# Layer 0 as one block with counted semaphores, and a third of the C products on GpSimd

**Profiler page.** One profiled execution on the slowest core, in us unless ns is written; L12 is line 12 of the kernel. 1 busy time (PEld: TensorE's weight loads), 2 busy tenths in 40 slices (PEclk: granted clock), 3 DMA queues, 4 the chain that ended last, 5 costly groups with the idle time before them and its releaser, 6 DMA issues. The chain is left out here.

```text
span 1191.2 us, 12383 instructions; the slowest of 8 cores (1172.9 to 1191.2 us)
## 1 busy us (share of the span) xinstructions
PE 943.6 (79%) x4458; PEld 631.0 (53%) x4458; DVE 910.1 (76%) x1242; ACT 521.7 (44%) x1056; POOL 423.2 (36%) x235
## 2 busy tenths in 40 slices
PE   5375787876888787886775879997499689996998
PEld 2142344443344443433332554444399689996998
DVE  3499999999989989999985936774949993509533
ACT  3434536645635554645544325661254221113452
POOL 0354555666555637646721000001377700002100
PEclk9578698998888898997987868997699889998799
DMA  6333235332512222313401150211000000000001
GB/s 155 97 54 64 55 80 83 63 72 61 93 53 81 64 72 62 79 41 106 126 5 41 43 119 1 46 40 35 1 1 2 1 1 1 1 1 1 1 30 31
DMA packets 25038, 58.43 MB, mean 49 GB/s; under 512 B 4019, under 2 KB 10656, under 8 KB 24592
## 3 DMA queue, kind: packets, MB, share of 16 engines
q1 hardware_dynamic: 24978, 57.65, 21.3%
HBM read 52.04 MB, written 5.60 MB: 48 GB/s over the span
## 5 line engine op out<-in xcount | busy, mean ns | idle before, releaser
L802 POOL TENSOR_TENSOR arena<-delta_u,b_and_c 128x768 f32<-128x768 f32 x144 | 288.8, 2024 | 218.0 <-DMA b_and_c<-bc_scratch 177.7
L866 DVE TENSOR_TENSOR_SCAN arena<-psum,state,arena 128x384 f32<-128x384 f32 x288 | 274.9, 994 | 12.4 <-PEq L229 9.1
L918 PE MATMUL psum<-arena,ident 128*128 128x384 f32 x576 | 233.5, 539 | 48.3 <-DVE arena L872 48.1
L808 ACT ACTIVATE psum<-delta,A 128x384 f32<-128x384 f32 x288 | 165.3, 577 | 174.6 <-DVE arena L866 174.4
L872 DVE TENSOR_TENSOR arena<-arena,b_and_c 128x768 f32<-128x768 f32 x144 | 209.2, 1456 | 0.1
L918 PEld LDWEIGHTS psum<-arena,ident 128*128 128x128 f32 x576 | 113.2, 206 | 156.8 <-DVE arena L872 82.0
L2059 PE MATMUL psum<-arena,minus_weights 96*96 96x144 f32 x752 | 92.5, 286 | 0.7 <-ACT arena L1411 0.7
L2059 PEld LDWEIGHTS psum<-arena,minus_weights 96*96 96x96 f32 x752 | 92.2, 163 | 0.9 <-ACT arena L1411 0.9
L654 PE MATMUL psum<-conv_in,arena 128*128 128x384 f32 x144 | 56.3, 534 | 32.3 <-DVE u L737 23.3
L1346 POOL TENSOR_TENSOR arena<-arena,rows 96x1152 f32<-96x1152 f32 x8 | 21.4, 2673 | 162.2 <-DVE arena L1383 162.2
L1813 ACT ACTIVATE arena<-psum,fc1b 128x1104 f32<-128x1104 f32 (+1 forms) x50 | 59.2, 1184 | 45.0 <-PE psum L1777 45.0
(11 more groups left out here) (193 smaller groups left out, 1730.1 us busy)
## 6 DMA issues: line engine op xcount, KB each, us to landing
b_and_c<-bc_scratch SPq DMA_DIRECT2D x48, 768.0 KB, 7.3
transformed_weights<-in_wsed SPq DMA_DIRECT2D x1, 2304.0 KB, 12.5
arena<-in_x SPq DMA_DIRECT2D x1, 1728.0 KB, 14.7
spec_in_scratch<-arena SPq DMA_DIRECT2D x6, 288.0 KB, 3.5
out<-arena SPq DMA_DIRECT2D x6, 288.0 KB, 2.5
x_piece<-in_x SPq DMA_DIRECT2D x5, 324.0 KB, 7.8
arena<-spec_in_scratch SPq DMA_DIRECT2D x2, 612.0 KB, 8.4
m<-in_m SPq DMA_DIRECT2D x2, 576.0 KB
```

The costliest lines, as they stand in the source:

```text
L802: nc.gpsimd.tensor_tensor(k.hw[:, slot(of, n), :, :], of.du[:, m, :].unsqueeze(1).to_broadcast([128, 2, TT]), k.bc[:, bc_slot(of, p), 0, : ...
L808: nc.scalar.activation(decay_bank(i), of.delta[:, n % ND, :], ACT.Exp, scale=k.A[:, at:at + 1]).then_inc(sem, 1)
L866: nc.vector.tensor_tensor_scan(k.hw[:, slot(piece, n), sub, :], decay_bank(i), k.hw[:, slot(piece, n), sub, :], k.state[:, at:at + 1], ALU ...
L918: last = nc.tensor.matmul(piece.acc[m][:, 0:TT], k.t["ident"][:], k.hw[:, slot(piece, n), sub, :], start=p == 0 and sub == 0, stop=p == NS ...
```

**Starting point.**

- time before, median of 3: 1190.87 us (1190.59 to 1194.38)
- profiled execution, its time: 1193.21 us
- span of its slowest core: 1191.2 us (others from 1172.9 us)
- busy over the span: PE, DVE, ACT, POOL: 79%, 76%, 44%, 36%
- GpSimd inputs, L802: 144, 288.8 us in all
- VectorE scans, L866: 288, 274.9 us in all
- VectorE products with C, L872: 144, 209.2 us in all

**Computes.**

```python
xz = jnp.einsum('bhwc,oc->bhwo', x_hwc, in_proj_w)        # 192 -> 768
xin, z = jnp.split(xz, 2, axis=-1)
xact = _silu(conv3x3_depthwise(xin) + conv_b)
xp = jnp.einsum('bld,od->blo', x_flat, x_proj_w)          # dt_low, Bp, Cp
delta = jax.nn.softplus(dt_low @ dt_proj_w.T + dt_proj_b)
# per token t, channel d (384), state s (16):
#   h = exp(delta * A) * h + (delta * u) * B ;   y = sum_s h * C
y = _selective_scan(x_flat, delta, A, Bp, Cp, D_param)    # 2304 tokens
out = layernorm(y) * ln_g + ln_b
out = out * _silu(z)
fused = fuse_w @ (out_proj_w @ out) + fuse_b
return x + instance_norm(fused)
```

**Change tried.** All pieces of layer 0 up to the last one's scan are now one block. Semaphores that were taken afresh in each piece are now counted on: `mark` gives a piece its base in a counter that goes on, and `at(n)` adds to it. A window of the schedule (one piece) no longer ends in a barrier; explicit waits stand for what the barrier gave. The scan is a class with one numbering over all pieces. Per pair of states VectorE makes the scans of three channel groups and then two products with C; GpSimd makes the third product, then the three inputs of the next pair. The load of B and C of pair P+2 is issued in pair P. All due numbers are new.

```diff
+    def mark(self, name, increments):
+        if name not in self.counted:
+            self.counted[name] = self.sems(1)[0], 0
+        sem, base = self.counted[name]
+        self.counted[name] = sem, base + increments
+        return Signal(sem, base)
...
+BY_POOL = ND - 1
+STEPS = Dues(
+    load=(0.261, 0), first_load=(0.99, 0), first_decays=(0.964, 0), decays=(0.107, 0.286), scan=(0, 0.058),
+    times_c=(0.813, 0.108), pool_c=(0.04, 0), inputs=(0.161, 0), sum_0=(0, 0), sum_1=(0.107, 0),
+    sum_2=(0.278, 0))
...
-        for n in range(STEPS):
-            yield n / END
-            states(n)
-            yield (n + .5) / END
-            if n >= 1:
-                outputs(n - 1)
-        yield N / END
-        if STEPS:
-            outputs(N - 1)
+        def vector(dve):
+            for P in pairs:
+                for m in range(ND):
+                    n = ND * P + m
+                    yield (P % PAIRS + STEPS("scan", m)) / PAIRS
+                    if n == 0:
+                        dve.wait_ge(self.reset, 1)
+                    dve.wait_ge(self.inp, n + 1)
+                    for i in (2 * n, 2 * n + 1):
+                        dve.wait_ge(self.decay, i + 1)
+                        at = self.column(n, i % 2)
+                        states = self.hw(n)[:, i % 2, :]
+                        nc.vector.tensor_tensor_scan(states, self.decay_bank(i), states, k.state[:, at:at + 1],
+                                                     ALU.mult, ALU.add).then_inc(self.scanned, 1)
+                for m in range(BY_POOL):
+                    yield (P % PAIRS + STEPS("times_c", m)) / PAIRS
+                    self.outputs(dve, nc.vector, ND * P + m, self.times_c)
...
+            for P in pairs:
+                yield (P % PAIRS + STEPS("pool_c")) / PAIRS
+                if P:
+                    pool.wait_ge(self.times_c, BY_POOL * P)
+                    self.outputs(pool, nc.gpsimd, ND * P - 1, self.pool_c)
+                if P + 1 < ALL:
+                    for m in self.inputs(pool, P + 1):
+                        yield (P % PAIRS + STEPS("inputs", m)) / PAIRS
...
+    def load(self, sp, P):
+        if P >= BC:
+            sp.wait_ge(self.times_c, BY_POOL * (P - BC + 1))
+            sp.wait_ge(self.pool_c, P - BC + 1)
...
-    k.together(*piece_streams(k, 0, work[:1]), setup_weights(k, work[1]))
     for j in range(1, NT):
-        beside = (gates(k, ps[j], work[1], k.last_gates), load_residual(k)) if j == NT - 1 else ()
-        k.together(*piece_streams(k, j, work, n_pe=ND), *beside)
+        windows.append(streams)
+    k.together(k.windows(*windows))
```

More of the change, by code:

```diff
@@ L224, in beside, with windows, program @@
         return {name: program(name) for name in names}
+    def windows(self, *windows):
+        def program(name):
+            return lambda eng: (due for stages in windows for due in merged([st[name](eng) for st in stages if name in st]))
+        return {name: program(name) for name in ("sync", "tensor", "vector", "scalar", "gpsimd")}
     def together(self, *stages):
@@ L318, in load_weights @@
     rest = [name for name in LOADS if name not in FIRST]
+    ready["weights"] = (loaded, 16 * (len(rest) + len(k.set_up) + 1))
     def sync(sp):
@@ L379, in tensor @@
             yield .15 + .05 * m
+            if m == 0:
+                after(pe, before, "weights")
             if m:
@@ L546 @@
+    delta=(0.869, 0), delta_u=(0.884, 0), conv_span=0.214)
 FINISH = Dues(
[L547 to L555, removed]
+    sums=(0.027, 0), mean=(0.06, 0), centred=(0.116, 0.05), square=(0.177, 0.031), variance=(0.279, 0),
@@ L557, in sync, with fetch @@
+    rstd=(0.315, 0), gate_proj=(0.289, 0.089), gate_sigmoid=(0.345, 0.128), gate=(0.377, 0.128),
+    norm=(0.354, 0.16), affine=(0.396, 0.14), gated=(0.439, 0.138), out_proj=(0.739, 0.036), out=(0.871, 0.185),
+    statistics=(0.887, 0.107))
+def fetch(k, piece, due, replaced=None):
+    fetched = k.mark("fetched", 16)
+    piece.fetched = fetched
     def sync(sp):
         yield due
+        if piece.j:
+            sp.wait_ge(*fetched.at(0))
+        if replaced is not None:
+            sp.wait_ge(*replaced.z_mm.at(ND))
@@ L582, in prepare @@
     n_dve = ND - n_pe
+    kept_rows, border = k.mark("kept_rows", 0 if alone else 1), k.mark("border", {0: 3, NT - 1: 1}.get(j, 0))
+    in_mm, copied, conv, conv_pe = (k.mark(*of) for of in (("in_mm", ND), ("copied", ND), ("conv", 9 * n_dve), ("conv_pe", n_pe)))
+    gated, u_done, xp_mm, xp_done = (k.mark(*of) for of in (("gated", 3 * ND), ("u_done", ND), ("xp_mm", 1), ("xp_done", 1)))
+    dt_mm, soft, plus, bc_out = (k.mark(*of) for of in (("dt_mm", ND), ("soft", 2 * ND), ("plus", 2 * len(chunks)), ("bc_out", 16)))
+    delta, du = k.mark("delta", len(chunks)), k.mark("du", len(chunks))
+    piece.bc_out, piece.delta_done, piece.du_done, piece.soft = bc_out, delta, du, soft
+    piece.copied, piece.conv, piece.conv_pe, piece.n_dve = copied, conv, conv_pe, n_dve
     at = 1 if j == 0 else 2
@@ L589, in prepare @@
     DT = XP + 1
-    emptied = ([(copied, m + 1) for m in range(ND)] + [(u_done, n + 1) for n in range(n_pe)] + [(xp_done, 1)]
-               + [(soft, 2 * m + 2) for m in range(ND)])
+    emptied = ([copied.at(m + 1) for m in range(ND)] + [u_done.at(n + 1) for n in range(n_pe)] + [xp_done.at(1)]
+               + [soft.at(2 * m + 2) for m in range(ND)])
     def bank(use):
@@ L599, in bank_free @@
             pe.wait_ge(*emptied[use - len(work)])
+        elif use == 0 and vacated is not None:
+            pe.wait_ge(*vacated)
     def sync(sp):
         yield due("x_proj_out")
[L604 to L607, removed]
+        sp.wait_ge(*xp_done.at(1))
+        sp.dma_start(piece.bc, k.xp[R:R + 2 * NS, :]).then_inc(bc_out.sem, 16)
     def gpsimd(pool):
@@ L709, in scalar @@
             yield due("softplus", n)
[L710 to L713, removed]
+            act.wait_ge(*soft.at(2 * part.stop))
+            nc.scalar.activation(piece.delta[:, part, :], piece.delta[:, part, :], ACT.Exp, scale=-1.0).then_inc(plus.sem, 1)
+            act.wait_ge(*plus.at(2 * n + 1))
+            nc.scalar.activation(piece.delta[:, part, :], piece.delta[:, part, :], ACT.Ln, bias=1.0).then_inc(plus.sem, 1)
     def vector(dve):
@@ L925, in gates, with __init__, column, hw @@
-def gates(k, piece, bank, to):
+BY_POOL = ND - 1
[3 more added lines that the diff above has]
+    sum_2=(0.278, 0))
+class Scan:
+    PAIRS = NS // 2
+    N = PAIRS * ND
+    ALL = PAIRS * NT
+    def __init__(self, k):
+        self.k = k
+        (self.decay, self.inp, self.scanned, self.kept, self.times_c, self.pool_c, self.summed,
+         self.reset, *self.bc_in) = k.sems(8 + BC)
+    def column(self, n, sub):
+        p, m = divmod(n % self.N, ND)
+        return m * NS + 2 * p + sub
+    def hw(self, n):
+        return self.k.hw[:, n % HW, :, :]
+    def decay_bank(self, i):
+        return self.k.decays[i % DECAYS][:, 0:TT]
+    def inputs(self, pool, P):
+        k = self.k
+        of = k.pieces[P // self.PAIRS]
+        for m in range(ND):
+            n = ND * P + m
+            yield m
+            if m == 0:
+                pool.wait_ge(self.bc_in[P % BC], 16 * (P // BC + 1))
+            if P % self.PAIRS == 0 and m < of.chunks:
+                pool.wait_ge(*of.du_done.at(m + 1))
+            if n >= HW:
+                pool.wait_ge(self.summed, n - HW + 1)
+            k.nc.gpsimd.tensor_tensor(self.hw(n), of.du[:, m, :].unsqueeze(1).to_broadcast([128, 2, TT]),
+                                      k.bc[:, P % BC, 0, :, :], ALU.mult).then_inc(self.inp, 1)
+    def exponential(self, act, i):
+        k = self.k
+        of = k.pieces[i // (2 * self.N)]
+        n, sub = divmod(i, 2)
+        if i % 2 == 0 and n % self.N < of.chunks:
+            act.wait_ge(*of.delta_done.at(n % self.N + 1))
+        if i >= DECAYS:
+            act.wait_ge(self.scanned, i - DECAYS + 1)
+        at = self.column(n, sub)
+        k.tables(EXP_LN)
+        k.nc.scalar.activation(self.decay_bank(i), of.delta[:, n % ND, :], ACT.Exp,
+                               scale=k.A[:, at:at + 1]).then_inc(self.decay, 1)
+    def keep(self, act, n):
+        k = self.k
+        act.wait_ge(self.scanned, 2 * n + 2)
+        at = self.column(n, 0)
+        k.nc.scalar.activation(k.state[:, at:at + 2], self.hw(n)[:, :, TT - 1], ACT.Copy).then_inc(self.kept, 1)
+    def outputs(self, eng, engine, n, done):
+        if n < self.N * (NT - 1):
+            eng.wait_ge(self.kept, n + 1)
+        else:
+            eng.wait_ge(self.scanned, 2 * n + 2)
+        engine.tensor_tensor(self.hw(n), self.hw(n), self.k.bc[:, n // ND % BC, 1, :, :], ALU.mult).then_inc(done, 1)
+    def load(self, sp, P):
+        k = self.k
+        of, p = k.pieces[P // self.PAIRS], P % self.PAIRS
+        if p == 0:
+            sp.wait_ge(*of.bc_out.at(16))
+        if P >= BC:
+            sp.wait_ge(self.times_c, BY_POOL * (P - BC + 1))
```

(133 more changed lines are left out.)

354 lines of the change are left out of this document (129 added, 225 removed).

**Estimate beforehand.** VectorE was taken to bound layer 0's stretch. With VectorE at 84 us plus 2 for dependencies, a piece takes 86 us, 7.5 less in each of six: 1190.9 - 45 = 1146 us, range 1118 to 1178.

**Outcome.** Change in run time: -6.4%.

The changed kernel took 1116.28 us (median of 4), the kernel before 1191.19 us (median of 4). The ratio is 0.9361, with a 95% interval of 0.9338 to 0.9384: 6.4% faster. One of the four executions took 1147.82 us, with four of the eight cores at a granted clock of 0.84 where the others had 0.89, and such executions are left out of the ratios. The profiled execution has a span of 1114.5 us on its slowest core, against 1191.2 us.

The account below looks back on a forecast made before the run.

Parts of the forecast that it names:

- VectorE bounds the stretch: Stretch of layer 0 where the change acts: VectorE is busy in 56.5 of 60 us, 93.7 us a piece.
- the two engines exclude each other: Products with C on VectorE and GpSimd do not run side by side: 0.93 us alone, 2.30 behind a GpSimd operation.
- the wait of a product: VectorE's products with C: average wait rises from 0.59 to 0.75 us with GpSimd busy three quarters of the time.
- the limit of the shared access: Excluding operations per piece: GpSimd's 58 and about 6, VectorE's about 18, together 82 us, the new limit.
- the barriers: Barriers that end a piece of layer 0 cost VectorE little beyond the other terms; no separate saving given.
- the loads: Loads of B and C have a longer lead in the new order, so they should not bind.
- The way to end slower: GpSimd becomes the engine everything waits for: 96 us a piece, near 1205 us; chance of slower 0.09.

**Why the prediction was wrong, and where it was right.**

The prediction was 1146 us, range 1118 to 1178; measured were 1116.28 us. The side was right and the gain too small: 45 us forecast, 75 us measured. What failed is the size of one term, the wait of VectorE's products; the kind of contention was right. A piece below is a sixth of layer 0's tokens, and a product is that of the states with C for one step.

**The main cause of the outcome.** 48 of 144 products with C went from VectorE, the engine that bounds layer 0, to GpSimd, in an order in which both engines take turns. VectorE's time for products fell from 209.2 to 120.8 us, 88.4 us less, and the kernel's by 75. With all products back on VectorE and everything else new, the kernel took 1212.94 us against 1116.28: in the new order the move is worth 97 us on the slowest core, and 80 to 92 us on the median core. The new order alone is thus no gain (1195.14 us for the kernel before beside that run). The move depends on the order: with the old order and barriers left as they were, it took 1217.0 us, a loss. With GpSimd's inputs two steps later in its order it took 1166.45 us against 1195.28 for the kernel before beside it, a gain of 2.6%. The rest of the 75 us needs the new order.

**Right: VectorE bounds the stretch, and the two engines exclude each other.** Before, one product that takes 0.93 us alone took 2.30 us behind an operation of GpSimd. With three products and three inputs started together, the three products took 7.47 us. The Trainium skill says the same in "SBUF — State Buffer", section "Who interferes with whom": a tensor_tensor with both inputs in SBUF contends with GpSimd's reads, and one of the two blocks. By the same section an instruction of VectorE with at most one SBUF input does not contend (outside its two-port modes); the scans, whose decays come from PSUM, should then not be touched, and the traces agree: their mean was 994 ns in both kernels.

**Wrong, the main step: the wait of a product.** The prediction took the wait of VectorE's product to rise from 0.59 to 0.75 us, since GpSimd would be busy three quarters of the time. GpSimd was busy 295.84 of 360 us, even more, and the wait fell to 0.38 us (1.31 - 0.93). On 16 products that is 5.9 us of the 6.5 us by which a piece was shorter (79.5 us) than forecast (86). The wait followed from how the operations are placed, not from how busy the other engine is. After its inputs GpSimd holds its next operation, its own product, until VectorE's two are made. With that hold alone taken away GpSimd was just as busy (297.78 of 360 us), and yet VectorE's product rose from 1.29 to 1.55 us over the whole run, GpSimd's own from 1.91 to 2.27 us, a piece from 79.5 to 84.2 us, and the kernel to 1152.83 us. So the hold accounts for 4.7 of the 6.5 us by which a piece was shorter than forecast. Even without it the product waited 0.62 us and not 0.75.

**Wrong: the limit of the shared access.** Operations of both engines that exclude each other were summed to 82 us a piece and called the new limit. The piece took 79.5. The sum was a few us too high. The records of operations in a row overlap a little: three inputs in a row took 5.36 us, 1.79 each and not 1.81, and a second product recorded with 0.94 us was followed after 0.87. It was near enough to show that the shared access is nearly full: in 360 us VectorE was idle for 26.3, and GpSimd's idle 64.2 us a good half stood in its wait for VectorE's products.

**Mis-sized: the barriers.** The prediction said that they cost little and gave nothing for their removal. With them back alone the kernel took 1133.18 us, so they were worth 16.9 us, 2.8 us each. This is not on top of the term above: what was neither scans nor products came to 12.9 us a piece (79.5, less 45.6 for the scans and 21.0 for the products), where the prediction had 11.7 and 2 for dependencies. Part of what the barriers gave went into VectorE's waits for the decays of ScalarE, 0.9 us before and 12.7 after in 360 us.

**Right for the new order, but not seen as a condition: the loads.** The prediction said that the loads of B and C would not bind, since they have a longer lead. They do not: GpSimd's wait for them fell from 177.7 to 43.9 us, and the latter is one wait, before the first scan. But the longer lead is not the whole reason: with all products back on VectorE, in the same new order, GpSimd waited 157.6 us for them, though VectorE hardly felt it. What the prediction missed is that the move itself brings them onto the path where the order is not changed. With the move in the old order GpSimd waited 191.9 us for loads and its own late operations held VectorE up. With its inputs two steps later in its order, the wait fell to 87.0 us and the time to 1166.45 us.

**The way to end slower** that the prediction named (GpSimd becomes the engine that all wait for, waits for loads among it, near 1205 us) is close to what the move in the old order did, at 1217.0 us. The Trainium skill warns of the move in "Perfetto Trace Analysis", section "Optimizing Scalar/DVE Operations": as the two share a port, offloading between them might not help. The runs here show both outcomes: 1217.0 us in one order and 1116.28 us in another, where the kernel before took 1195.14 and 1191.19 us.

**What stays open.** The share of grouping the products, apart from the hold, was not isolated: with the products put between the scans the kernel took 1178.15 us, but through idle time of VectorE that rose from 26.3 to 70.5 us in 360, while the product kept its mean of 1.31 us. From the move in the old order with later inputs (1166.45 us) to the changed kernel are 50 us, of which the barriers are some 17; no run splits the rest between the hold, the order of VectorE and the due numbers of the other streams. Nor does a run show why, with all products back on VectorE, one core fell 22 us behind the rest.

**What to carry to other kernels.**

When two engines exclude each other, sum their excluding operations to find the limit, but don't price the waits by how busy the other engine is: look at which operations start together, and let one engine hold back while the other makes a short group. Before work is moved to an engine with a fixed order, follow the cycle that it closes: here the moved product released the buffer whose load the same engine needed two operations later. An idle wait on a nearly full engine can be worth more than it costs, so test it before taking it away. And where the slowest core counts, look at the median core beside it, since it may tell another story.

**What was not expected of the hardware.**

Blocked operations were handed on one for one: with three products of VectorE and three inputs of GpSimd ready together, neither engine kept the access for a second operation. From the second of the six on each took about 2.5 us, and 7.47 and 6.77 us were needed for what takes 2.8 and 5.4 us alone. And the engine that waits for the access counted as busy in the profile: with the hold taken away, GpSimd's product went from 1.91 to 2.27 us, with the same work.
